# Value products of a pair of heads in one group behind the last query product, and the first query evacuated ahead of the second maxima

## The edit

On TensorE all eight value products of a pair (four key tiles, two heads) are issued in one group behind the third score block and the second head's query product; before, two key tiles stood behind the third block, ahead of that query product (behind it in the latents step alone), and two behind the fourth. On VectorE the evacuation of the first head's query stands ahead of the second maxima instead of behind them.

```diff
@@ TensorE, step @@
                     if k == 2:
-                        if latents is not None:
+                        if Q is not None:
                             query(Q, 1)
                         if T is not None:
-                            values_of(T, 0)
-                            values_of(T, 1)
-                        if Q is not None and latents is None:
-                            query(Q, 1)
+                            for kt in range(TT):
+                                values_of(T, kt)
                         if latents is not None:
 
                             pe.wait_ge(q_evac[1], Q.n2)
                             latent(0, q_bank, latents)
                     if k == 3:
-                        if T is not None:
-                            values_of(T, 2)
-                            values_of(T, 3)
                         if latents is not None:
@@ VectorE, step @@
+                    if k == 1 and Q is not None:
+                        query_first(Q)
                     dve.wait_ge(scores[k], S.n1)
                     dve.tensor_reduce(neg_max[:, S.buf, 2 * k:2 * k + 2], s_bank[k % 2][:], AX.X, ALU.max,
                                       negate=True).then_inc(rowmax[k], 1)
...
                     else:
-                        if k == 1 and Q is not None:
-                            query_first(Q)
                         turn_block(S, k - 1, O is None and S.pair < 2)
```

## The computation

```python
q = (x @ wq_a_w + wq_a_b) @ wq_b_w + wq_b_b          # 16 heads of 128 + 64 (rotary)
ckv = x @ wkv_a_w + wkv_a_b                          # latent 64, shared rotary key 64
kv = (compressed_kv @ wkv_b_w + wkv_b_b).reshape(bs, seq_len, N_HEADS, NOPE + V_HD)
...
scores = jnp.einsum('bqhd,bkhd->bhqk', qf, kf) / math.sqrt(V_HD)
probs = jax.nn.softmax(scores.astype(jnp.float32), axis=-1).astype(qf.dtype)
out = jnp.einsum('bhqk,bkhd->bqhd', probs, v)
out = out.reshape(bs, seq_len, N_HEADS * V_HD)
return out @ wo_w + wo_b
...
x = _layernorm(x + attention(x), axis=-1)
x = _layernorm(x + experts(x), axis=-1)
```

## The kernel as it stood

| | |
|---|---|
| time, median of 3 runs | 1271.43 us (1269.91 to 1273.34) |
| profiled execution | 1272.29 us, span 1270.5 us |
| granted TensorE clock | 0.975 of full speed |
| busy: PE / DVE / ACT / POOL | 92% / 80% / 55% / 54% |
| chain that ended last | PE 43%, DVE 15%, SP queue 11%, issue 11%, POOL 11% |
| idle ahead of ACT L776 (exponentials) | 237.4 us, of it 234.5 us for DVE L994 (maxima) |
| idle ahead of DVE L994 | 37.8 us, of it 37.1 us for PE L516 (scores) |

### One profiled run, no edit

One profiled execution on the slowest core, in us unless ns is written; L12 is line 12 of the kernel. 1 busy time (PEld: TensorE's weight loads), 2 busy tenths in 40 slices (PEclk: granted clock), 3 DMA queues, 4 the chain that ended last, 5 costly groups with the idle time before them and its releaser, 6 DMA issues.

```text
span 1270.5 us, 18841 instructions
## 1 busy us (share of the span) xinstructions
PE 1173.9 (92%) x5680; PEld 799.8 (63%) x5680; DVE 1020.7 (80%) x1382; ACT 696.1 (55%) x1582; POOL 692.0 (54%) x510
## 2 busy tenths in 40 slices
PE   6889999999999999999999999999767999999995
PEld 4655565556556556556655655656436888888885
DVE  2689999899899989989998998999634666766664
ACT  2466565565656566566666666665433545445552
POOL 1355566665756666575666557657414344444354
PEclk8899999999999999999999999999977999999998
DMA  6178687778868777787887788688861011111010
GB/s 261 28 189 188 147 200 184 191 183 199 197 164 203 188 183 182 193 200 170 200 191 181 175 199 201 166 191 190 201 179 67 17 47 36 50 50 35 31 34 34
DMA packets 107406, 188.16 MB, mean 148 GB/s; under 512 B 29800, under 2 KB 67056, under 8 KB 106736
## 3 DMA queue, kind: packets, MB, share of 16 engines
q1 hardware_dynamic: 107376, 187.80, 60.2%
HBM read 44.06 MB, written 9.44 MB: 42 GB/s over the span
## 4 chain that ended last, share of the span: by engine, by line
PE 43%; DVE 15%; SPq 11%; issue 11%; POOL 11%; ACT 4%; DMA 3%; POOLq 0%; DVEq 0%; ACTq 0%
SPq L328 10%; PE u_bank L478 7%; DVE arena L946 4%; PE s_bank L617 4%; PE s_bank L619 4%; PE s_bank L618 4%; PE q_bank L448 3%; PE s_bank L514 3%; PE s_bank L516 3%; PE s_bank L515 3%; DVE neg_max L994 3%; POOL q_lo L1215 2%; PE q_bank L430 2%; POOL roped L1220 2%; DVE rot L931 2%
## 5 line engine op out<-in xcount | busy, mean ns | idle before, releaser
L776 ACT ACTIVATE arena<-s_bank,neg_max 128x512 f32<-128x512 f32 x512 | 347.1, 684 | 237.4 <-DVE neg_max L994 234.5
L994 DVE TENSOR_REDUCE neg_max<-s_bank 128x2 f32<-128x1024 f32 x256 | 307.0, 1199 | 37.8 <-PE s_bank L516 37.1
L946 DVE STREAM_TRANSPOSE arena<-arena 128x1024 f32<-128x1024 f32 x256 | 315.3, 1232 | 12.7 <-ACT arena L776 9.8
L478 PE MATMUL u_bank<-arena,v_lat 128*64 128x512 f32 x1024 | 250.4, 611 | 11.6 <-DMA arena<-arena 11.5
L1215 POOL TENSOR_TENSOR q_lo<-roped,q_hi 128x512 fp32r<-128x512 f32 x128 | 167.1, 1305 | 170.1 <-ACT q_hi L739 170.1
L514 PE MATMUL s_bank<-k_hi,q_hi 128*128 128x512 f32 x512 | 214.2, 418 | 12.0 <-ACT arena L776 8.9
L516 PE MATMUL s_bank<-k_hi,q_lo 128*128 128x512 f32 x512 | 202.1, 395 | 0.0
L515 PE MATMUL s_bank<-k_lo,q_hi 128*128 128x512 f32 x512 | 202.0, 394 | 0.0
L1254 POOL TENSOR_TENSOR u_lo<-arena,u_hi 128x512 fp32r<-128x512 f32 x64 | 89.2, 1394 | 167.7 <-ACT u_hi L839 166.9
L448 PE MATMUL q_bank<-cq,wq_split 128*128 128x512 f32 x384 | 132.0, 425 | 28.2 <-DVE rot L931 11.1
L478 PEld LDWEIGHTS u_bank<-arena,v_lat 128*64 128x64 f32 x1024 | 62.9, 137 | 134.2 <-issue 116.2
(11 more groups left out here) (147 smaller groups left out, 2152.6 us busy)
## 6 DMA issues: line engine op xcount, KB each, us to landing
arena<-arena SPq DMA_DIRECT2D x1024, 128.0 KB, 2.4
inv_b<-inv_scratch SPq DMA_DIRECT2D x128, 128.0 KB, 3.4
x_t<-in_xT SPq DMA_DIRECT2D x8, 512.0 KB, 5.6
x_b<-in_x SPq DMA_DIRECT2D x8, 512.0 KB, 6.0
x_scratch<-z SPq DMA_DIRECT2D x8, 512.0 KB, 3.9
x_t<-x_scratch SPq DMA_DIRECT2D x8, 512.0 KB, 4.0
x_b<-x_scratch SPq DMA_DIRECT2D x8, 512.0 KB, 3.2
out<-z SPq DMA_DIRECT2D x8, 512.0 KB, 3.2
```

Of the source, the lines that this page charges most:

```text
L478: mm = pe.matmul(u_bank[64 * h:64 * h + 64, :], v_lat[:, kt], rhs, start=(kt == 0), stop=(kt == TT - 1))
L776: e = act.activation(probs[:, k % 2, m * SEQ:(m + 1) * SEQ], s_bank[k % 2][:, m], ACT.Exp, bias=neg_max[:, S.buf, j:j + 1], accum_out=sums ...
L946: dve.transpose(rows[:, k // 2, 8 * (k % 2):8 * (k % 2) + 8], probs[:, k % 2].rearrange("p (a g c) -> p a g c", a=8, g=4)).then_inc(turned ...
L994: dve.tensor_reduce(neg_max[:, S.buf, 2 * k:2 * k + 2], s_bank[k % 2][:], AX.X, ALU.max, negate=True).then_inc(rowmax[k], 1)
```

## Forecast, written ahead of the run

A loop through TensorE and VectorE was taken to bound the attention: eight loops of 12.9 us plus 7 us side work, given as 110.6 against 109.5 us per batch, 9 us in all: 1280 us, 1260 to 1298 in 8 of 10 cases.

## On the chip

Change in run time: +1.1%.

| | before | after |
|---|---|---|
| time, median | 1270.89 us (1269.91 to 1273.34, 4 runs) | 1285.32 us (1285.2 to 1286.74, 4 runs) |
| ratio | | 1.0113, 95% interval 1.0096 to 1.0131 |
| span of the profiled execution | 1270.5 us | 1283.3 us |
| busy in the span: PE / DVE | 1173.9 / 1020.7 us | 1176.5 / 1013.0 us |
| one batch, first evacuation to first evacuation | 109.45 us (471.44 to 580.89) | 111.62 us (476.45 to 588.07) |

The change makes the kernel 14.4 us slower. In the profiled executions, whose spans differ by 12.8 us, all of it lies in the attention: the first and last of the 64 evacuations of a first head's query ("first evacuation" from here on) start at 26.5 and 892.2 us before, at 26.0 and 906.1 us after, 14.4 us further apart.

A forecast was written before the change was run, and what follows sets the result against it.

The forecast's parts named there:

- the loop behind it: Attention, per pair: first evacuation, last query product, values, fourth score block, fourth maxima, VectorE back to evacuation; 12.9 us.
- the side work: Per batch: residual, statistics, latents and keys lie partly on the loop; 7 us on top of eight loops.
- TensorE's own work: TensorE in a plain pair, one without side work: about 12.5 us.
- VectorE's idle time: VectorE ahead of the fourth maxima in a pair: over 1 us idle.
- What the change takes away: TensorE, per pair: one switch between value products and other products, 0.2 us less, at most 13 us over 64 pairs.
- signals and the last matmul's end: Part of the loop, added to query, values and score block: about 0.35 us.
- the swap ends a wait, some 1 us per batch: In one pair per batch the query product waited about 1 us for the evacuation; VectorE's swap ends that.
- The rival of the prediction: Loop stays below what already sets the pace; saved switches and ended wait count fully, about 12 us: 1259 us; faster 0.28.

## Afterwards

### Why the prediction was right, and where its sizes were off

**The direction and the time.** I predicted 1280 us in a range of 1260 to 1298 us and slower with a chance of 0.57. Measured: 1285.32 us, 14.4 us or 1.13% above the kernel before, about 5 us above my figure. The way and the loop behind it were right; that the figure came so near is in part luck (below, at the side work).

**The main cause.** The kernel became slower because the new order closes a ring of 12.95 us per pair of heads, which is longer than the 12.5 us of TensorE's own work. After the change the second head's query product waits for the first head's evacuation and all value products and the fourth score block stand behind it. VectorE's fourth maxima wait for that block, and VectorE's order leads from them through a transpose, the next first maxima, the scaling, the rotated part, another transpose and the reciprocals back to the next evacuation. I forecast 12.9 us for this ring. The timeline after has 12.95 us from one evacuation to the next (504.50 to 517.45 us), and the four steps of a batch without side work take 12.99, 12.95, 12.85 and 12.88 us, against 12.15, 12.51, 12.39 and 12.11 us before. Two runs bear it out. With TensorE's new order and VectorE's old one, the second maxima stand in the ring too (1.1 us from start to start); these steps took 13.99 to 14.09 us and the kernel 1338.5 us. With the changed kernel and only two of the four key tiles put back behind the fourth block, the kernel took 1273.34 us: 12 of the 14.4 us came back. There the fourth score block starts 0.05 us behind the second block's exponentials in most pairs, so another and shorter ring sets the pace (12.57 to 12.70 us).

The Trainium skill, "PSUM — Partial Sum Buffer", section "Engine vs sequencer instructions", says that the queues of ScalarE, VectorE and GpSimd are strictly first in, first out and that matmuls start and complete in program order. The trace agrees: VectorE stood idle for 1.46 us ahead of the fourth maxima at 511.21 us, though the transpose of the third block stood behind them, and the exponentials that it needs had ended at 510.27 us.

**VectorE's idle time.** I forecast over 1 us per pair ahead of the fourth maxima. One pair shows 1.46 us; over the kernel the wait of the maxima for scores rose from 37.1 to 70.0 us.

**TensorE's own work.** I took 12.5 us for it in a pair without side work, and that was right: from one first score block to the next it took 12.51 and 12.48 us before (491.24, 503.75 and 516.23 us), without idle time. Against this pace the ring costs 0.45 us. From one first evacuation to the next, however, the four such steps took 12.29 us on average before, as the two directly behind a step with side work took only 12.15 and 12.11 us; the ring leaves no room for this, and measured so each of the four lost 0.63 us.

**The side work.** This is the term of the sum that was mis-sized. I put 7 us per batch for residual, statistics, latents and keys on top of eight loops. I also added up wrongly: 8 x 12.9 + 7 is 110.2 us and not 110.6 us, so the terms give 0.7 us per batch and 1277 us. The batch after took 111.62 us, so the side work was 111.62 - 8 x 12.92 = 8.3 us. The rise per batch was 2.17 us instead of 1.1 us: 4 x 0.63 from the plain steps, 0.47 from the step with the keys' lower parts, less 0.10 and 0.71 us in the two steps around the latents; the step with the residual and the statistics took 14.42 us in both. Eight times 2.17 us would be 17.4 us; it came to 14.4 us as not every batch rose alike: the first, from first evacuation to first evacuation, took 115.3 us before and 114.9 us after. So the slip in the sum and the unequal batches each brought the forecast and the measured time about 3 us closer together; that is luck.

**What the change takes away.** I put 0.2 us per pair on the saved switch, at most 13 us in all, and no row gave that size. From start to start one group of four tiles took 3.58 us and two groups of two 1.87 us each, so it is about 0.15 us, some 10 us over 64 pairs; the value products' busy time fell by 13.4 us, from 250.4 to 237.0 us. From the query product to the fourth maxima I had 5.57 us and 0.35 us for signals and the last matmul's end; it was 5.94 us (505.27 to 511.21 us). The wait of the query product in the latents step, 4.8 us in 5 waits between 300 and 800 us, fell to 0.9 us, and that step shrank from 17.50 to 16.79 us. Both savings are real and both are inside the 14.4 us: on a ring of 12.95 us it is the ring's length that counts, and the saved switch had already shortened it. The Trainium skill, "Perfetto Trace Analysis", section "Identifying the Most-Contended Engine", says to find the bottleneck engine by occupancy, and to judge how near TensorE is to its peak by matmul FLOPs and the share of weight loads, not by matmul busy time. Here TensorE's matmuls were the busiest before (105.44 of 109.45 us in a batch) and after (105.81 of 111.62 us), its weight loads took 64.57 and 64.84 us, and the time still rose; the waits between engines decided.

**The swap on VectorE.** I counted it as gain only, 1 us per batch. Alone it made the kernel no faster: 1273.19 us, ratio 1.0014 (1.0001 to 1.0027). It puts the second maxima 0.63 us later, and the fourth block waits for that bank's exponentials; the steps without side work grew to between 12.59 and 12.71 us and ate up the 0.7 us of the latents step. My step "the swap ends a wait, some 1 us per batch" was mis-sized: over 8 batches it promised 8 us, and the swap alone was about 2 us slower instead.

**The rival of the prediction**, that the loop stays below what already sets the pace and the time is 1259 us, fell in its premise: the loop of 12.95 us is above the 12.5 us that TensorE needs. Where the loop was short enough, with three tiles ahead and one behind the fourth block, the kernel took 1271.21 us and was no faster than before. TensorE set the pace of the steps without side work in both (12.58 and 12.48 us without idle time), and with two groups no switch was saved. Where the 0.7 us went that the latents step won there stays open, and what the saved switch alone is worth in time does too, as no run had one group and no longer ring.

**What else I had wrong on the way.** I expected the group to be free behind the fourth block (1398.33 us, since nothing then covers the second block's exponentials and TensorE idles 1.88 us ahead of the fourth block; by my estimate about 45 us of it are the clock, which fell to 1.2 GHz 30 times), and nearly free ahead of the last query product (1327.53 us, since ScalarE's order puts that product's evacuation ahead of the third block's exponentials and the next first block waits 1.33 us). The order of a pair in this kernel is held by several rings that are close together: 12.5 us of TensorE's work, 12.6 to 12.7 us through the second block's exponentials once the maxima are swapped, 12.95 us through the first evacuation.

### What to carry to other kernels

Where two engines are both over 90% busy, as TensorE and VectorE were in a batch here (105.44 and 101.21 of 109.45 us), and each runs in its program's order, list the rings, from an instruction over every engine back to the same one in the next round, and add up start to start; the longest sets the pace, and moving work along one engine takes it out of one ring and puts it into another. Value products between two score blocks are not filler to be collected: they cover maxima and exponentials of the block before them, and too many of them hold back the block behind them. Ask of each reordering both what it covers and what it delays, and look at every bank and every queue, not only at the ring that one has found.

### What the runs showed of the hardware

A query product that had to wait for its bank cost more than one that hadn't. Three cases in the timeline after, 503 to 518 us:

```profile
503.05 0.30 PEld L448 LDWEIGHTS q_bank<-cq,wq_split 128*128 128x128 f32 x2 [0.63 <-DVE rot L926]
503.05 0.73 PE L448 MATMUL q_bank<-cq,wq_split 128*128 128x512 f32 x2 [0.21 <-DVE rot L926]
...
503.62 0.39 PE L514 MATMUL s_bank<-k_hi,q_hi 128*128 128x512 f32 x1
...
505.27 0.30 PEld L448 LDWEIGHTS q_bank<-cq,wq_split 128*128 128x128 f32 x2 [0.55 <-DVE roped L932]
505.27 0.74 PE L448 MATMUL q_bank<-cq,wq_split 128*128 128x512 f32 x2
...
513.68 0.31 PEld L448 LDWEIGHTS q_bank<-cq,wq_split 128*128 128x128 f32 x2
513.79 0.63 PE L448 MATMUL q_bank<-cq,wq_split 128*128 128x512 f32 x2
...
514.26 0.40 PE L514 MATMUL s_bank<-k_hi,q_hi 128*128 128x512 f32 x1
```

Unhindered, the weight load starts 0.11 us ahead of the matmul, and the next matmul group starts 0.47 us after it (513.79 to 514.26). After a wait, load and matmul start together, and the next group starts 0.57 us later ahead of a score block (503.05 to 503.62) and 0.67 us later ahead of the value products (505.27 to 505.94). So such a wait costs about 0.1 us more than its idle time, and the switch to the value products may be the rest of the 0.2 us. The Trainium skill, "TensorE: Matmul & The Clock Gate", section "Step-by-step: what each phase is for", says that weight loads are pulled ahead of matmuls in flight; the trace shows it at 513.68 us, and not behind the two waits. It does not show it directly behind the value products either, where nothing was waited for: in the kernel before, load and matmul of the second head's query both start at 499.83 us, and the score block follows 0.57 us later.

The granted clock of the profiled executions was 0.975 before and 0.978 after, and from 60 to 900 us, which is nearly all of the attention, TensorE had its full 2.4 GHz in both, so the clock has no part in the result. It had one where the group of value products stood behind the fourth block: TensorE idled 1.88 us ahead of the fourth block, was busy for 12.53 of 14.41 us in a step, and the clock fell to 1.2 GHz in the next one, which took 15.99 us. With the group ahead of the last query product, where TensorE idled 1.33 us ahead of the next first block, the mean granted clock from 60 to 940 us was 1.00.
